# A new table of TensorE's jobs between score tiles, with the work of ScalarE, GpSimd and SyncE rearranged around it

### Which function is being tuned?

```python
x = x + _L0_xattn_ref(_layernorm(x, axis=-1), ctx_2048, L0_xattn_Wq, ...)
x = x + _L0_ffn_ref(_layernorm(x, axis=-1), L0_ffn_w_gating, L0_ffn_w_linear)
...
# in _L0_xattn_ref
q = _fq_sym(q, axis=-1)
k = _fq_sym(k, axis=-1)
v = _fq_sym(v, axis=2)
attn = jnp.einsum('bhqd,bhkd->bhqk', q, k)
attn = jax.nn.softmax(attn.astype(jnp.float32), axis=-1)
attn = _fq_unsigned(attn, axis=-1)
out = jnp.einsum('bhqk,bhkd->bhqd', attn, v)
out = jnp.transpose(out, (0, 2, 1, 3)).reshape(B, N, C)
return out @ Wp + bp
...
# in _L0_ffn_ref
def _qdot(x, w, out_dtype=BF16):
    return jnp.dot(x.astype(E4M3), w.astype(E4M3), preferred_element_type=out_dtype)
```

### What does the change do?

- A value product stands in one slot with its 64 matmuls, where it was cut in two halves of 32. Before, slots 0, 1, 3, 4, 5, 7, 8, 9, 10, 11, 13, 14 and 15 held a job; after it 0, 2, 4, 5, 8, 10, 12, 13 and 14 do. The third and fourth products of a token tile come in slots 0 and 4 of the next one.
- ScalarE does its copies out of `misc` one tile earlier in its own order.
- The softmax reciprocals are no longer spread over 32 channels by GpSimd: TensorE takes 16 matmuls, one a head, whose weights are a broadcast column, in place of four.
- The magnitudes of the feed-forward weights come from one pass of ScalarE a piece, in place of three passes of GpSimd; `w_out` has its own buffer.
- Two heads in four, not one, are written as bytes, transposed as 16-bit words and widened by GpSimd.
- VectorE's residual moves from slot 12 to 15, the row statistics and moments to the next token tile, and the copy of the moments is gone. The load of the residual's input, the store of its result and the next load of weights are issued at other places, and the store no longer waits for its own landing.

The diff, cut to its core (declarations of tiles and semaphores are left out in part):

```diff
@@ -51,7 +51,7 @@
 KEYS = T
-PAIRED = (0,)
+PAIRED = (0, 1)
 ROUND = 12582912.0
...
@@ -499,11 +498,9 @@
         bn = sb("bn2", [P, 6], FP32)
-        mv = sb("mv2", [P, 2], FP32)
-        w_neg = sb("w_neg", [P, WC], FP32)
+        w_out = sb("w_out", [P, WC], BF16)
         w_in = sb("w_in", [P, WC], FP32)
         w_sig = sb("w_sig", [P, WC], FP32)
-        w_out = w_neg[:, :].bitcast(BF16)[:, 0:WC]
         ps_most = [ctx.enter_context(nc.psum_tensor(f"scores_most{i}", [P, 3, BANK], FP32)) for i in range(2)]
...
@@ -551,6 +548,11 @@
             def _(sp):
+                def residual_in(t):
+                    sp.wait_ge(s_x1, t)
+                    sp.dma_start(xres[:, :], x2[t * P:(t + 1) * P, :]).then_inc(s_xres, 16)
...
@@ -565,9 +567,9 @@
                         sp.dma_start_transpose(probT[:, G % GROUPS_KEPT, j, :, :], prob_at(j, KEYS).bitcast(FP16)).then_inc(s_probT[j], 16)
-                    if h == 13 and t > 0:
-                        sp.wait_ge(s_x1, t)
-                        sp.dma_start(xres[:, :], x2[t * P:(t + 1) * P, :]).then_inc(s_xres, 16)
+                    if h == 1 and t > 1:
+                        residual_in(t - 1)
+                residual_in(NT - 1)
...
@@ -575,18 +577,15 @@
-                def spread(t):
-                    pool.wait_ge(s_rtotal, t + 1)
-                    wait(pool, s_proj, t)
-                    nc.gpsimd.tensor_copy(rsum[:, :, :], rtotal[:, :].unsqueeze(2).broadcast_to([P, H, HD])).then_inc(s_rsum, 1)
+                def biased_residual(t):
+                    wait(pool, s_x1out, 16 * t)
                     pool.wait_ge(s_xres, 16 * (t + 1))
...
                     pool.dma_start(x1_d[t * P:(t + 1) * P, :], x1[:, :]).then_inc(s_x1out, 16)
-                    pool.wait_ge(s_x1out, (t + 1) * 16)
...
@@ -596,21 +595,18 @@
-                    pool.wait_ge(s_win, n * 32 + 32)
-                    nc.gpsimd.tensor_scalar(w_sig[:, :], w_in[:, :], E4M3_SHIFT, 0.0, ALU.mult, ALU.max).then_inc(s_wabs, 1)
-                    wait(pool, s_wout, n * 32)
-                    nc.gpsimd.tensor_scalar(w_neg[:, :], w_in[:, :], -E4M3_SHIFT, 0.0, ALU.mult, ALU.max).then_inc(s_wabs, 1)
-                    pool.wait_ge(s_wabs, n * 3 + 2)
-                    nc.gpsimd.tensor_tensor(w_sig[:, :], w_sig[:, :], w_neg[:, :], ALU.add).then_inc(s_wabs, 1)
-                    pool.wait_ge(s_wabs, n * 3 + 3)
+                    pool.wait_ge(s_wabs, n + 1)
                     nc.gpsimd.tensor_scalar(w_sig[:, :], w_sig[:, :], E4M3_LEAST, None, ALU.max).then_inc(s_wsig, 1)
...
                     pool.wait_ge(s_wsum, n + 1)
+                    wait(pool, s_wout, n * 32)
                     nc.gpsimd.tensor_tensor(w_out[:, :], w_in[:, :], w_sig[:, :], ALU.subtract).then_inc(s_wr, 1)
...
                     pool.dma_start(wld_flat[n, :, :], w_out[:, WG:WC]).then_inc(s_wout, 16)
+                    if n + 1 < WN:
+                        load_weights(n + 1)
...
@@ -626,57 +622,55 @@
                 for t in range(NT):
-                    if t > 0:
-                        spread(t - 1)
+                    split(NG * t)
                     if t + 1 < NT:
...
                         q_repeat(t + 1)
-                    split(NG * t)
+                    if t > 1:
+                        store(t - 2)
                     round_weights(2 * t)
-                    load_weights(2 * t + 1)
                     split(NG * t + 1)
+                    if t > 0:
+                        biased_residual(t - 1)
+                    split(NG * t + 2)
                     round_weights(2 * t + 1)
-                    if t + 1 < NT:
-                        load_weights(2 * t + 2)
-                    split(NG * t + 2)
-                    if t > 0:
-                        store(t - 1)
                     split(NG * t + 3)
-                spread(NT - 1)
+                store(NT - 2)
+                biased_residual(NT - 1)
                 store(NT - 1)
...
             def _(pe):
-                def pv_part(G, c):
+                def pv(G):
                     g = G % NG
-                    if c == 0:
-                        for j in range(GROUP):
-                            if paired(GROUP * G + j):
-                                pe.wait_ge(s_split, pair_number(GROUP * G + j) + 1)
-                            else:
-                                pe.wait_ge(s_probT[j], 16 * (G + 1))
-                    for kb in range(4 * c, 4 * c + 4):
+                    for j in range(GROUP):
+                        if paired(GROUP * G + j):
+                            pe.wait_ge(s_split, pair_number(GROUP * G + j) + 1)
+                        else:
+                            pe.wait_ge(s_probT[j], 16 * (G + 1))
+                    for kb in range(NT):
                         for j in range(GROUP):
...
                                                     stop=(kb == NT - 1), skip_group_check=True)
-                    if c == 3:
-                        last.then_inc(s_pv, 1)
+                    last.then_inc(s_pv, 1)
...
-                    pe.wait_ge(s_rsum, t + 1)
-                    for g in range(NG):
-                        last = nc.tensor.matmul(pm[:, g * P:(g + 1) * P],
-                                                rsum[:, g * GROUP:(g + 1) * GROUP, :].rearrange("p h d -> p (h d)"),
-                                                ident[:, :], start=True, stop=True)
+                    pe.wait_ge(s_rtotal, t + 1)
+                    for h in range(H):
+                        g, j = h // GROUP, h % GROUP
+                        last = nc.tensor.matmul(pm[j * HD:(j + 1) * HD, g * P:(g + 1) * P],
+                                                rtotal[:, h:h + 1].broadcast_to([P, HD]), ident[:, :],
+                                                start=True, stop=True, skip_group_check=True)
                     last.then_inc(s_R, 1)
...
@@ -710,49 +704,46 @@
                     if t > 0 and h == 0:
-                        pv_part(NG * t - 2, 2)
-                        pv_part(NG * t - 2, 3)
-                    if h == 1 and t < NT:
-                        wait(pe, s_attn, NG * t - 1)
+                        if t > 1:
+                            pe.wait_ge(s_x1, t - 1)
+                        else:
+                            pe.wait_ge(s_attn, 2)
+                        pv(NG * t - 2)
+                    if t < NT and h == 2:
+                        if t > 0:
+                            pe.wait_ge(s_attn, NG * t - 1)
+                        else:
+                            pe.wait_ge(s_q3T, 1)
                         q_transposes(t, 1)
-                    if t > 0 and h in (3, 4):
-                        if h == 3 and t < NT:
+                    if t > 0 and h == 4:
+                        if t < NT:
                             pe.wait_ge(s_q3T, 2 * t + 2)
-                        if h == 3 and t == NT:
+                        else:
                             pe.wait_ge(s_attn, NG * t - 1)
-                        pv_part(NG * t - 1, 2 * h - 6)
-                        pv_part(NG * t - 1, 2 * h - 5)
+                        pv(NG * t - 1)
                     if t > 0 and h == 5:
...
                         recip_rows(t - 1)
-                    if t < NT and h in (7, 8):
-                        if h == 7 and t == 0:
+                    if t < NT and h == 8:
+                        if t > 0:
+                            pe.wait_ge(s_attnT, t)
+                        else:
                             pe.wait_ge(s_q3T, 2)
-                        if h == 7 and t > 0:
-                            pe.wait_ge(s_attnT, t)
-                        pv_part(NG * t, 2 * h - 14)
-                        pv_part(NG * t, 2 * h - 13)
-                    if h == 9 and t + 1 < NT:
+                        pv(NG * t)
+                    if t + 1 < NT and h == 10:
                         pe.wait_ge(s_attn, NG * t + 1)
                         q_transposes(t + 1, 0)
-                    if t > 0 and h in (10, 11):
-                        if h == 10 and t + 1 < NT:
+                    if t < NT and h == 12:
+                        if t + 1 < NT:
                             pe.wait_ge(s_q3T, 2 * t + 3)
-                        if h == 10 and t + 1 == NT:
+                        else:
                             pe.wait_ge(s_attn, NG * t + 1)
-                        project(t - 1, 2 * h - 20)
-                        project(t - 1, 2 * h - 19)
-                    if t < NT and h in (13, 14):
-                        if h == 13 and t == 0:
-                            pe.wait_ge(s_q3T, 3)
-                        if h == 13 and t > 0:
-                            pe.wait_ge(s_x1, t)
-                        pv_part(NG * t + 1, 2 * h - 26)
-                        pv_part(NG * t + 1, 2 * h - 25)
-                    if t < NT and h == 15:
-                        pe.wait_ge(s_attn, NG * t + 2)
-                        pv_part(NG * t + 2, 0)
```

(54 more changed lines are left out.)

### What does the profiler show before the change?

How to read it: one execution, slowest core, us unless ns; L and a number is a source line. 1 busy time by engine, 2 the same in 40 slices (tenths; PEclk the granted TensorE clock), 3 DMA queues, 4 the chain that set the end, 5 groups by cost and what they waited for, 6 DMA issues and landing times. The chain is left out here.

```text
span 1271.6 us, 19602 instructions
## 1 busy us (share of the span) xinstructions
PE 947.2 (74%) x6868; PEld 419.0 (33%) x6868; DVE 992.7 (78%) x1660; ACT 833.4 (66%) x1193; POOL 719.0 (57%) x495
## 2 busy tenths in 40 slices
PE   8999877586855766667777767666646763899997
PEld 3444432232322323323333333322323322344443
DVE  4899997689867878788888897877868981667776
ACT  1112007687767877778777787777758881788886
POOL 1221426677787787787697877987678781000000
PEclk9999995557667777667676777866777776899999
DMA  7566307999989899899998899988989994600001
GB/s 256 126 153 145 104 2 169 163 156 177 161 163 179 162 174 169 165 167 168 179 173 175 162 192 165 182 168 156 172 162 169 176 173 132 251 1 34 35 1 66
DMA packets 530961, 186.88 MB, mean 147 GB/s; under 512 B 503728, under 2 KB 510896, under 8 KB 530864
## 3 DMA queue, kind: packets, MB, share of 16 engines
q1 hardware_dynamic: 521920, 160.73, 66.0%
q0 software_dynamic: 7936, 23.08, 7.5%
q10 hardware_dynamic: 1008, 1.84, 0.4%
HBM read 45.09 MB, written 14.68 MB: 47 GB/s over the span
## 5 line engine op out<-in xcount | busy, mean ns | idle before, releaser
L876 ACT ACTIVATE prob<-staged_scores,bias 128x2048 uint16<-128x2048 f32 (+1 forms) x256 | 512.8, 2003 | 13.5 <-DMA probT<-prob 5.3
L801 DVE CUSTOM_DVE_ANT_0 staged_scores<-scores_most,zero,stats 128x1536 f32<-128x1536 f32 x256 | 462.8, 1808 | 25.7 <-PE scores_most L706 17.7
L801 DVE CUSTOM_DVE_ANT_0 staged_scores<-scores_last,zero,least 128x512 f32<-128x512 f32 x256 | 207.2, 810 | 132.4 <-PE scores_last L706 103.4
L706 PE MATMUL scores_most<-k3T,q3T 96*128 96x512 bf16 x768 | 293.6, 505 | 1.2 <-ACT q3T L847 1.2
L706 PE MATMUL scores_last<-k3T,q3T 96*128 96x512 bf16 x256 | 130.7, 511 | 136.6 <-DVE floor L801 136.6
L860 ACT ACTIVATE bias<-floor,log 128x1 f32<-128x1 f32 x256 | 75.1, 293 | 191.3 <-DVE floor L801 190.5
L663 PE MATMUL misc<-probT,vint 128*32 128x128 f16 x4096 | 111.3, 273 | 84.3 <-issue 60.0
L622 POOL CAST probT<-wordsT 128x2048 uint16<-128x2048 uint8 x64 | 121.7, 1902 | 91.1 <-DMA x_scratch<-x 84.8
L663 PEld LDWEIGHTS misc<-probT,vint 128*32 128x32 f16 x4096 | 83.6, 122 | 167.7 <-issue 142.5
L706 PEld LDWEIGHTS scores_most<-k3T,q3T 96*128 96x128 bf16 x768 | 92.9, 121 | 118.4 <-issue 86.9
L600 POOL TENSOR_SCALAR w_sig<-w_in 128x768 f32<-128x768 f32 x32 | 89.0, 2781 | 67.9 <-DMA w_in<-in_L_ffn_w_linear_dram 66.5
(11 more groups left out here) (111 smaller groups left out, 1390.7 us busy)
## 6 DMA issues: line engine op xcount, KB each, us to landing
w_in<-in_L_ffn_w_gating_dram POOLq DMA_DIRECT2D x32, 256.0 KB, 5.3
x_in<-in_x_dram SPq DMA_DIRECT2D x16, 256.0 KB, 2.6
cols<-in_x_columns_dram SPq DMA_DIRECT2D x4, 1024.0 KB, 5.6
xres<-in_x_dram SPq DMA_DIRECT2D x16, 256.0 KB, 4.6
w_in<-in_L_ffn_w_linear_dram POOLq DMA_DIRECT2D x32, 128.0 KB, 5.9
wg_scratch<-w_neg POOLq DMA_DIRECT2D x32, 128.0 KB, 3.8
x_scratch<-x POOLq DMA_DIRECT2D x16, 256.0 KB, 5.6
x1c<-x_scratch SPq DMA_DIRECT2D x4, 1024.0 KB, 10.4
```

Source lines behind the costliest of these rows:

```text
L706: nc.tensor.matmul(out, q3T[0:PARTS * HD, h, :], k3T[0:PARTS * HD, h, u * BANK:(u + 1) * BANK], start=True, stop=True).then_inc(s_scores, 1)
L801: return nc.vector.tensor_tensor_reduce(staged[:, T % STAGES, u * BANK:(u + n) * BANK], scores, zero[:, :].broadcast_to([P, n * BANK]), st ...
L876: nc.scalar.activation(out, src, ACT.Exp, bias=bias[:, T % 2:T % 2 + 1], scale=-1.0, accum_out=sums[:, t % 2, h:h + 1]).then_inc(s_exp, 1)
```

### What were the times without the change?

| | us |
|---|---|
| median of 3 runs | 1269.99 |
| lowest and highest | 1263.45, 1272.15 |
| the profiled execution, its time | 1273.43 |
| its span in the trace | 1271.6 |
| TensorE (PE) busy | 947.2 (74%) |
| VectorE (DVE) busy | 992.7 (78%) |
| ScalarE (ACT) busy | 833.4 (66%) |
| GpSimd (POOL) busy | 719.0 (57%) |

### Did it help?

The edit saved 5.1% of the run time.

| | before | after |
|---|---|---|
| median, us | 1267.0 (4 runs, 1263.45 to 1272.15) | 1203.26 (4 runs, 1200.2 to 1203.94) |
| ratio | | 0.9489, 95% interval 0.9446 to 0.9532 |
| span of the profiled execution, us | 1271.6 | 1198.2 |
| first to last start of VectorE's score passes, us | 194.6 to 1046.0 | 194.9 to 973.4 |

The change made the kernel 5.1% faster. The stretch between VectorE's first and last score pass went from 851.4 to 778.5 us; what comes before and after it is the same within 1 us. So the attention gave all of the 73 us of the span.

What follows compares the result with a forecast made beforehand. The prediction took VectorE's waits for scores from in-order TensorE, held back by ScalarE's copies, as the bound: about 40% of 148 us idle returns, 1270 - 60 = 1210 us, range 1174 to 1250.

Steps and rivals of the forecast that it cites:

- share of 40%: Attention: about 40% of VectorE's 148 us idle time over 256 tiles was estimated to come back, 60 us.
- VectorE paces the attention: Attention: VectorE busy 162.94 of 200 us, idle 0.58 us a tile, some 148 us over 256 tiles.
- TensorE's jobs that wait for ScalarE's copies hold back the scores: Between score tiles: in-order TensorE waits for ScalarE's copies, 20.1 us at query transposes; last-quarter scores come late, 47.9 us in 25 waits.
- GpSimd is not on the path: Attention: GpSimd's added and dropped work was taken not to affect the time.
- GpSimd gains 64 widenings and drops 32 passes of 2773 ns and their additions: GpSimd's queue: 64 byte widenings of 1902 ns are added; 32 passes of 2773 ns and their additions go.
- A second byte head shortens the transposes: TensorE's value products: transposes for three groups of four become shorter as a second head goes in bytes; no separate size given.
- Free slots after nearly every job help: TensorE's job table: a free slot follows nearly every job, easing the wait for scores; no separate size given.
- The other side: Whole value product in one slot at the lower clock: 1.3 us more stall, 64 products, 83 us; near 1293 us; slower 0.06.

### Why was the prediction right in its time, and where a step of it failed?

The forecast was 1210 us with a range of 1174 to 1250, and 1203.26 us was measured, against 1267.0 before. The cause that the runs showed: TensorE takes its work in order, and between score tiles it stood waiting for late partners, so that VectorE, which paces the attention, waited for scores. One partner was GpSimd, whose queue for a token tile was too long; the other was ScalarE, whose copies out of the shared PSUM bank came a tile late. With only GpSimd lightened (magnitudes of the weights on ScalarE, no wait for a store's landing) the old kernel took 1226.62 us, 38 us less than the 1264.75 measured beside it; with ScalarE's copies moved one tile up as well it took 1185.99 us, another 41 us. These two parts are more than all of the gain.

That the forecast came within 7 us is in part luck. It had one of the two partners, whose correction alone gains nothing, and put the other at nothing; its share of 40% was an estimate for which it named no source.

- *VectorE paces the attention, and its idle time there, 148 us, is what can be won; 40% of it comes back.* Right in the main. The idle time before VectorE's score passes fell from 158.1 to 94.1 us over the kernel, 64 us, and the stretch of the attention got 73 us shorter. The share came out at 64 of 158. But not all of the 148 us could be won: 0.14 us before each of 256 last quarters, 34 us, stood in every kernel.
- *TensorE's jobs that wait for ScalarE's copies hold back the scores.* Right, but only half of the matter. Before, VectorE waited 2.50 us on average at head 11 of token tiles 1 to 14, behind an output projection that stood until ScalarE had copied the queries; with the copies moved up it was 0.14 us. The forecast had looked at the query transposes, where TensorE waited 20.1 us in 400; at the last quarters right behind these VectorE waited no longer than in an undisturbed tile, and the wait that it had stood behind the projection. The copies moved alone, in the old kernel, gained nothing all the same (1271.93 us, ratio 1.0045, 1.0014 to 1.0077): the value products were still late behind GpSimd, and ScalarE, now asking earlier, stood 110.7 us before its copies, against 8.8. On top of the lightened GpSimd the same move gave 41 us.
- *GpSimd is not on the path.* This is the step that failed; the forecast gave no row for it. The longest wait of the old kernel, 3.92 us on average at head 0 of token tiles 1 to 14 and 55 us in sum, was for GpSimd: the value product of the third group started 0.10 us after GpSimd had widened its bytes, in 13 of the 14 token tiles, and GpSimd came to them only after a piece of the weights. With that widening moved ahead of the weights the wait at head 0 went, 2.15 us came up at head 4 behind the next widening, and the time fell to 1246.95 us only. Lightening the queue removed both (0.14 us at heads 0 and 4). The profile hid this: that slot waits for five semaphores, and in 10 of the 16 token tiles its idle time was booked as "issue", 60.0 us on the page, in five as a wait for ScalarE's copy, and once only as one for GpSimd.
- *GpSimd gains 64 widenings and drops 32 passes of 2773 ns and their additions.* Miscounted: two scaling passes and an addition go for each piece of weights (2.78 + 2.77 + 1.81 us), 236 us in all, against 122 us of added widenings. GpSimd's busy time fell from 719.0 to 592.3 us.
- *Busy shares as a guide.* The Trainium skill ("Perfetto Trace Analysis", section "Identifying the Most-Contended Engine") says to optimise the engine with the highest occupancy first, and for VectorE, ScalarE and GpSimd it takes the busy share as that measure. Here this points to VectorE (78%), and it was VectorE's idle time that came back; but lightening GpSimd, at 57% the least busy of the three, gave 3.0%, so the share alone does not tell where the work has to be taken away. The Trainium skill ("Perfetto Trace Analysis", section "Identifying Dependency Chains") sends the reader to the semaphores that an instruction waits for, and the trace agrees: of the five that the third group's product waited for, GpSimd's came last in 13 of 14 token tiles, 0.10 us before the start.
- *A second byte head shortens the transposes, and the products come when these are done.* It was worth nothing. With one byte head in the new kernel it took 1200.57 us, and the ratio to the old kernel was 0.9479 against 0.9489. In token tiles 1 to 14 of the new kernel every product starts over 1.6 us after its group has landed and been widened.
- *Free slots after nearly every job help.* Not needed, and at a loss with what else came with them. The old table with products in halves, GpSimd lightened and copies moved up took 1185.99 us, some 14 us less than the whole change (ratio 0.9374 against 0.9489). In the new table the jobs of slots 5, 13 and 14 have no free slot ahead of them.
- *The other side: a whole product in one slot stalls scores by 1.3 us, 64 times, 83 us.* The direction is borne out, not the size; the 1.3 us had no row behind it. The new kernel has VectorE waiting 1.13 and 1.08 us before the three quarters of heads 10 and 14, each two heads behind a whole product, and ScalarE idle for 66.2 us before its copies of the products; with products in halves, GpSimd lightened and copies moved up these are 0.38, 0.0 and 36.9 us. VectorE's idle time before all three quarters is 22 us longer in the new kernel (59.8 against 37.4), and the net loss of all the rest of the change is 14 us. The largest of these waits stand behind whole products, but that the products make them is read from their place only; no run has the new table with products in halves, nor the reciprocals as 16 matmuls, the later residual or the order on GpSimd by themselves, and how the loss divides stays open.

### What carries over to other kernels?

When an engine that works in order waits on several semaphores, take the last end of each partner and hold it against the start, whatever the profile calls the wait: a difference of 0.1 us, tile after tile, names the one. An engine that is busy for 57% of the span, as GpSimd was, can set the pace if its queue holds long work, or a wait for its own store, ahead of short work that others wait for. And a fix tried alone can look worthless (ScalarE's copies moved up alone: 1.0045 of the old time) while another late partner holds the same loop, and be worth 41 us once that is gone; so test the parts of a change on top of each other, and drop the parts that give nothing.

### What did the runs show of the hardware?

The same four projection matmuls (two chunks in float32, the first half of the output projection) took 3.78 us in one token tile of the old kernel and 1.98 us in another, in the same slot:

```profile
444.87 1.98 PE L683 MATMUL misc<-Wp,attnT 128*128 128x512 f32 x4 [1.82 <-ACT q3T L847]
...
604.52 3.78 PE L683 MATMUL misc<-Wp,attnT 128*128 128x512 f32 x4 [0.54 <-ACT q3T L847]
```

The windows of the two give the granted clock (the number ahead of the last two: PEclk) as 0.50 and 1.00, its two levels of 1.2 and 2.4 GHz:

```profile
604.50:608.20 3.70, 3.68 (x5) 1.43 (x6) 1.34 (x2) 2.26 (x3) 1.93 (x1) 0.50 1.18 288
444.80:446.80 2.00, 1.93 (x5) 0.88 (x6) 1.09 (x2) 1.97 (x3) 0.28 (x1) 1.00 1.28 173
```

So one job's place in the table had two prices, and a sum by the mean duration hides it. VectorE's wait behind it, at head 11, was 1.22 us at the higher level (4 of the token tiles 1 to 14) and 2.70 to 3.23 us at the lower one (the other 10), so that the mean of 2.50 us is a price of the clock as well as of the late copy. And the magnitudes of a piece of weights, 128 x 768 in float32, took GpSimd 2.78 + 2.77 + 1.81 us in three passes, and ScalarE 0.83 us in one.
